# Router steps, the copy of k and one pair of maxima in other places of VectorE's and ScalarE's programs

## What was changed

In the softmax stage the bias of the router is added after step u = 6 in place of 8, and the steps behind it go to other places: `greater` stands alone after u = 12, `count_ahead` alone after 14, `keep_top` after 16, `sum_kept` and `invert_total` after 18. The layer norm's `mean_variance` goes from u = 10 to 16 and `add_eps` from 12 to 18. ScalarE takes the router's exponent in group 2 and copies k in group 3, each one group sooner. In chunk 9, the first with two pairs, for all tiles but the first, the first pair's maxima are taken in front of `clip_up(8)` and `activate(8)`, and only the second pair's behind them.

```diff
--- before.py
+++ after.py
@@ -755,9 +755,8 @@
                     exponents(4 * grp + 2)
                     if grp == 2 and not last:
                         copy_qk(0, M1)
+                        router_exp()
                     if grp == 3 and not last:
-                        router_exp()
-                    if grp == 4 and not last:
                         copy_qk(1, M0)
                     if grp == 5 and not last:
                         copy_combine()
@@ -971,13 +970,14 @@
             def body(t, last):
                 for k in range(first_chunk(t), CHUNKS):
                     pairs = pairs_beside(t, k)
-                    for j in pairs[:1] if t == 0 or len(pairs) == 1 else ():
+                    split = t == 0 or len(pairs) == 1 or len(pairs_beside(t, k - 1)) == 1
+                    for j in pairs[:1] if split else ():
                         reduce_max(*j)
                     clip_up(k - 1)
                     for j in pairs[1:] if t == 0 else ():
                         reduce_max(*j)
                     activate(k - 1)
-                    for j in pairs if t > 0 and len(pairs) == 2 else ():
+                    for j in pairs[1 if split else 0:] if t > 0 else ():
                         reduce_max(*j)
                     if t == 0 and k in (2, 4, 6, 8):
                         split_gu(k // 2 + 3)
@@ -992,34 +992,36 @@
                     if u == 6:
                         clip_up(CHUNKS - 1)
                         activate(CHUNKS - 1)
+                    if t + 2 < N:
+                        if u == 6:
+                            row_stats()
+                        if u == 16:
+                            mean_variance()
+                        if u == 18:
+                            add_eps()
                     if not last:
                         if u == 0:
                             pr.skip(M0)
-                        if u == 8:
+                        if u == 6:
                             add_router_bias()
                             pr.skip(M0)
-                        if u == 10:
+                        if u == 8:
                             largest_logit()
                             compare_logits()
-                        if u == 12:
+                        if u == 10:
                             shift_logits()
                             equal_or_greater()
+                        if u == 12:
+                            greater()
                         if u == 14:
-                            greater()
                             count_ahead()
+                        if u == 16:
+                            keep_top()
                         if u == 18:
-                            keep_top()
                             sum_kept()
+                            invert_total()
                         if u == 20:
-                            invert_total()
                             combine_weights()
-                    if t + 2 < N:
-                        if u == 6:
-                            row_stats()
-                        if u == 10:
-                            mean_variance()
-                        if u == 12:
-                            add_eps()
                     if u == 22:
                         norm_heads(0)
                 norm_heads(1)
```

## What the kernel has to compute

```python
xn = layernorm(x)
# attention
sim = einsum('bhid,bhjd->bhij', q, k) + bias[rp_bucket] * SCALE + causal
attn_out = softmax(sim) @ v @ Wo.T + bo
# router and experts
logits = xn @ router_weight.T + router_bias
topk_logits, topk_idx = top_k(logits, 4)
combine[row, topk_idx] = softmax(topk_logits)
gate, up = split(einsum('nd,ejd->nej', xn, gate_up_proj) + gate_up_proj_bias)
gate, up = minimum(gate, 7), clip(up, -7, 7)
act = (up + 1) * gate * sigmoid(1.702 * gate)
y = sum over experts of (act @ down_proj + down_proj_bias) * combine
out = x + attn_out + y
```

## The kernel as it stood

| | |
|---|---|
| time, median of 3 | 577.95 us (577.71 to 580.91) |
| profiled execution | 580.64 us, span 578.8 us |
| busy: PE, DVE, ACT, POOL | 538.7 (93%), 484.8 (84%), 454.0 (78%), 225.2 us (39%) |
| chain that ended last | PE 60%, DVE 17%, ACT 15%, issue 6% |

### Profiler output for the unedited kernel

How to read it: one execution, slowest core, us unless ns; L and a number is a source line. 1 busy time by engine, 2 the same in 40 slices (tenths; PEclk the granted TensorE clock), 3 DMA queues, 4 the chain that set the end, 5 groups by cost and what they waited for, 6 DMA issues and landing times.

```text
span 578.8 us, 9893 instructions
## 1 busy us (share of the span) xinstructions
PE 538.7 (93%) x3594; PEld 332.5 (57%) x3594; DVE 484.8 (84%) x922; ACT 454.0 (78%) x724; POOL 225.2 (39%) x189
## 2 busy tenths in 40 slices
PE   4879999999999999999999999989999999999985
PEld 3645556655565655755566555656557565665542
DVE  4799797998879897997979989799888989699871
ACT  2775788887887878878888878879788788897771
POOL 6684432543235331544226432354224532154200
PEclk9998999999999999999999999999999999999995
DMA  6860007100061003500072000720025000620000
GB/s 187 292 239 18 4 1 255 57 1 3 33 233 46 3 2 133 178 1 3 2 236 75 1 3 2 255 56 2 2 62 221 12 2 2 194 100 1 4 1 19
DMA packets 27377, 42.56 MB, mean 74 GB/s; under 512 B 2504, under 2 KB 17920, under 8 KB 25152
## 3 DMA queue, kind: packets, MB, share of 16 engines
q1 hardware_dynamic: 27040, 41.77, 21.9%
q10 hardware_dynamic: 288, 0.16, 0.1%
HBM read 26.82 MB, written 2.25 MB: 50 GB/s over the span
## 4 chain that ended last, share of the span: by engine, by line
PE 60%; DVE 17%; ACT 15%; issue 6%; DMA 1%; SPq 1%; POOL 0%; ACTq 0%; DVEq 0%; POOLq 0%
PE y L428 15%; PE gate_up L370 8%; PE gate_up L372 7%; PE gate_up L371 7%; ACT probs L686 6%; PE values_misc L474 5%; DVE row_max L901 5%; DVE u_buf L891 3%; DVE probs L910 3%; PE values_misc L444 3%; DVE row_max L902 3%; PE scores L444 2%; PE values_misc L485 2%; DVE s_buf L896 2%; PE scores L463 2%
## 5 line engine op out<-in xcount | busy, mean ns | idle before, releaser
L1081 POOL TENSOR_TENSOR aw_buf<-s_buf,comb_all 128x512 f32<-128x512 f32 x128 | 168.2, 1314 | 257.4 <-DVE s_buf L896 179.7
L428 PE MATMUL y<-aw_buf,dn_t 128*128 128x512 f32 x256 | 138.2, 632 | 0.0
L370 PE MATMUL gate_up<-xn_hi,gu_lo 128*128 128x512 f32 x256 | 131.6, 514 | 4.8 <-ACT s_buf L662 3.3
L686 ACT ACTIVATE probs<-probs 128x768 f32<-128x768 f32 x128 | 106.6, 844 | 17.6 <-DVE probs L910 17.6
L896 DVE SCALAR_TENSOR_TENSOR s_buf<-s_buf,u_buf 128x512 f32<-128x512 f32 x128 | 111.8, 873 | 4.3
L662 ACT ACTIVATE s_buf<-gate_up,gate_bias 128x512 f32<-128x512 f32 x128 | 87.6, 685 | 23.2 <-PE gate_up L372 18.8
L372 PE MATMUL gate_up<-xn_hi,gu_hi 128*128 128x512 f32 x256 | 101.3, 396 | 0.0
L371 PE MATMUL gate_up<-xn_lo,gu_hi 128*128 128x512 f32 x256 | 101.0, 394 | 0.0
L668 ACT ACTIVATE u_buf<-gate_up,up_bias 128x512 f32<-128x512 f32 x128 | 87.7, 685 | 2.5 <-PE gate_up L372 2.5
L910 DVE TENSOR_TENSOR probs<-scores,bias 128x768 f32<-128x768 f32 x64 | 60.7, 949 | 16.5 <-PE scores L463 16.4
L632 ACT COPY values_misc<-bias 128x768 f32<-128x768 f32 x64 | 51.4, 804 | 24.4 <-DVE row_max L902 22.1
(11 more groups left out here) (116 smaller groups left out, 679.3 us busy)
## 6 DMA issues: line engine op xcount, KB each, us to landing
comb_all<-comb_dram SPq DMA_DIRECT2D x16, 1024.0 KB, 6.8
q_rows<-qk_hi SPq DMA_DIRECT2D x16, 256.0 KB, 6.0
k_rows<-qk_hi SPq DMA_DIRECT2D x16, 256.0 KB, 6.0
x_in<-in_x SPq DMA_DIRECT2D x8, 256.0 KB, 3.2
probs<-in_gu_t SPq DMA_DIRECT2D x8, 256.0 KB, 5.1
bias<-dist_dram SPq DMA_DIRECT2D x4, 512.0 KB, 6.1
q_rows<-qk_lo SPq DMA_DIRECT2D x8, 256.0 KB, 6.0
k_rows<-qk_lo SPq DMA_DIRECT2D x8, 256.0 KB, 5.5
```

Of the source, the lines that this page charges most:

```text
L370: nc.tensor.matmul(dst, lo, rhs_hi, start=True, stop=False)
L428: nc.tensor.matmul(Y.ps[:], dn_t[:, k, :], aw_buf[:, k % AW_SLOTS, :], start=False, stop=False).then_inc(slot_free, 1)
L686: nc.scalar.activation(p, p, ACT.Exp).then_inc(probs_ready, 1)
L1081: nc.gpsimd.tensor_tensor(aw_buf[:, k % AW_SLOTS, :], s_buf[:, k % SU_SLOTS, :], comb_all[:, k // 2, :], ALU.mult).then_inc(weighted, 1)
```

## On the chip

| | before | after |
|---|---|---|
| time, median of 8 runs each | 578.36 us (577.57 to 580.91) | 575.33 us (572.98 to 576.88) |
| profiled execution | 580.64 us, span 578.8 us | 573.53 us, span 571.7 us |
| busy: PE, DVE, ACT, POOL | 538.7, 484.8, 454.0, 225.2 us | 537.0, 483.9, 453.5, 223.8 us |

What follows compares the result with a forecast made beforehand. The prediction took TensorE, busy in 93% of the span, as the bound, so only shortening its few waits pays. It took 0.95 us a tile, seven times, about 6.7 us, from 577.95: 571.3 us, range 567.5 to 576.5.

Steps and rivals of the forecast that it cites:

- The first term: Chunk 9: first pair's maxima ahead of `activate(8)` seed that bank in time; 0.3 to 0.6 us a tile, 0.45 in the middle.
- the second: Softmax stage: `greater` runs before GpSimd's split of q, k's copy fills ScalarE's gap; 0.3 to 0.8 us a tile, say 0.5.
- the term for the other moves: Softmax stage: moving the layer norm's steps and the last router steps shifts little work about and should cost nothing.
- The rival: Moved steps or chunk product beside other GpSimd work: 0.85 us stall in seven tiles, nothing gained, about 584 us; chance 0.07.

## Review

### Why the prediction was right in the direction and too large in the size

The prediction named two places, each in seven tiles, and added 0.45 us a tile for chunk 9 and 0.5 us for the softmax stage: 6.7 us. The kernel gained 3 to 5 us (ratio 0.9931, interval 0.9913 to 0.9948, of 578.36 us). The first term came out at 0.46 us a tile; the second was worth nothing. The measured 575.33 us still lies in the range of 567.5 to 576.5, and that is luck: the lower ends of the two terms, 0.3 and 0.3 us a tile, give no time above 573.8, and only the margin that the range had beyond them held the result.

- **Chunk 9, predicted 0.45 us a tile: it held, and it is the whole gain.** The maxima of the first of two pairs were put in front of a VectorE product that used to run beside GpSimd's weighting. The product fell from 1.63 to 0.69 us, the next bank's seeding on ScalarE waited 0.38 us in place of 2.39, and TensorE, which had waited 0.58 and 0.48 us for the two banks, waited once for 0.57: 0.49 us less, where the stretch of that tile fell by 0.44. That is the predicted mechanism, but for one part: the time lost beside GpSimd was mostly moved, not removed. `clip_up` of this chunk and of the next took 0.78 and 0.85 us in place of 0.42, which is 0.79 of the 0.94 us saved, and over the whole execution `clip_up` and the product together took 181.6 us, against 181.5 before. What paid is that the banks came free sooner. The size was a middle between 0.3 and 0.6 that no sum gave, so that it was met to 0.01 us is luck. The stretch between two softmax stages fell from 45.43 to 44.97 us, seven times, 3.2 us in all. With this order alone in the kernel before, the ratio was 0.9931 as well (0.9907 to 0.9955); with the softmax stage's moves alone it was 0.9997 (0.9973 to 1.002).
- **The softmax stage, predicted 0.5 us a tile: the measured gain is -0.05 us** in six tiles (22.57 us before, 22.62 after) and 0.41 in the seventh, which has no layer norm in the stage. The mechanism was there: the router step `greater` no longer ran beside GpSimd and fell from 1.24 to 0.42 us. The gain was there to be had as well: in the seventh tile, with k copied in its old place and the rest as changed, the stage took 21.74 us in place of 22.56. The step that failed is the term for the other moves, put at nothing: the prediction said that the layer norm's steps and the last router steps shift little work about, counted the earlier copy of k as a help, and said nothing of the first two router steps, which cost most. These moves took back what `greater` gave, in three places:
  - *The largest: two router steps (0.42 us) went between the bias additions u = 8 and 10.* The addition u = 10 frees the bank for the scores of u = 14, and TensorE then made two banks' scores in turn, the second 0.46 us behind the first, where before they ran side by side. The addition u = 16 started 0.47 us sooner than before, where 0.92 us was to be had. With just these two steps moved behind u = 10 the stage fell to 22.27 us, 0.35 less. This is the main cause of the missing gain, shown in the chip's times and, from the other side, by tile 6, which has no `row_stats` of the layer norm (0.87 us) in front of u = 8: there the banks ran side by side after the change too, and the same repair won nothing (22.15 and 22.16 us).
  - *The earlier copy of k does not fill a gap.* The prediction put it into ScalarE's wait of 1.09 us, but the same change that brought u = 16 forward had closed that wait to 0.30 us. With k copied in its old place, the rest as changed, the stage was 22.46 us: 0.16 less, and 0.41 less in tile 6.
  - *The layer norm's steps between u = 16 and 20.* `mean_variance` (0.37 us) stands on the chain of additions, and `add_eps` ran beside k's split for 1.12 us. With both behind u = 22 the stage was 22.52 us: 0.10 less. With `add_eps` alone one place sooner it took 0.17 us and the stage did not shrink (22.69). These three amounts were each taken alone, with the others in place; their sum was not tried.
- **The rival, moved steps that fall beside other GpSimd work, came true in part.** `add_eps` is such a step, with a stall of about 0.95 us in six tiles, but only little of it stood on the chain: with it one place sooner the stage grew by 0.07 us, and with it and `mean_variance` moved on to u = 22 it shrank by 0.10. The two `clip_up` steps of chunk 9 and the next are such steps too, and the stretch became shorter all the same. The 584 us that the rival gave also lacked the gain of chunk 9.

On the overlap itself: the page "SBUF — State Buffer" of the Trainium skill, section "Who interferes with whom", says that VectorE and GpSimd share a pair of ports as an exclusive lock, which a VectorE instruction wants with two inputs in SBUF or in a 2-port mode, and that a `tensor_reduce` never contends. The trace agrees: `add_eps` began at 350.93 us and ended with the split that had begun at 350.75 (1.12 us against 0.16 without it), and the reduction `count_ahead` took 0.41 to 0.42 us in every tile, in the tile shown with no split beside it before the change and beside the split of q after it. That `add_eps`, which has one input, ran in a 2-port mode is the rule's reading; no run here shows the mode.

### What to carry to other kernels

Where two banks go to and fro between engines, a small step between two of the consumer's instructions can be paid on the chain even if the engine has idle time elsewhere (here 0.42 us of steps cost 0.35 in one place, and two others cost 0.10 in another); so look, for each place, at which bank the next instruction frees and who is waiting for it. When a stall is removed, the gaps that other engines had because of it close as well, and a move meant to fill such a gap has to be priced against the new gap. Moving one engine's work also moves the work of those that it feeds: k's copy brought GpSimd's split along, and with it the stall. And a stall that is driven out of one step may turn up in the next, as in `clip_up`; what counts is then which bank comes free sooner.

### What the runs showed of the hardware

A wait of TensorE can be invisible as idle time. The product behind the scores of two banks, whose matmuls take 32 rows of the array each, began 0.39 us after them when they ran side by side and 0.83 when they ran in turn. In the windows of the stage's first 22.60 us, before and after (length, then PE, PEld, DVE, ACT and POOL busy, granted clock, DMA share, GB/s), the profile shows TensorE busy for 0.42 us more with the same work, and no idle time for the late bank:

```profile
341.37:363.97 22.60, 21.64 (x221) 12.81 (x219) 20.61 (x46) 19.31 (x33) 6.63 (x6) 1.00 0.10 24
```

```profile
337.78:360.38 22.60, 22.06 (x220) 13.18 (x219) 20.60 (x46) 19.36 (x32) 6.64 (x6) 1.00 0.10 29
```

The page "TensorE: Matmul & The Clock Gate" of the Trainium skill, section "Why this matters for your kernels", says that matmuls of few rows run at the same time when they lie in different row groups; the trace agrees, with starts 0.02 us apart for the two banks' scores (u = 12 on rows 0 to 63 of the array, u = 14 on rows 64 to 127), as long as both banks are free when TensorE comes to them.
